# A graph layer on one core: the third sums table is cleared in the first four steps of SyncE's loop

### What does this kernel compute?

```python
h = relu(layernorm(x))                       # 3125 x 160
s, v = h[:, :64], h[:, 64:].reshape(N, 32, 3)
skip_s, skip_v = s @ W_skip0, v @ W_skip1    # per component
s, v = s @ W_nl0, v @ W_nl1
sh1 = sqrt(3) * edge_attr_3 / norm(edge_attr_3)
w0, w1, w2, w3, w4 = split(relu(edge_attr_64 @ W_fc1) @ W_fc2)
xs, xv = s[dst], v[dst]                      # gathered per edge
tp = concat(w0*xs, w3*dot(xv, sh1), (w1*xs) x sh1, w2*xv, w4*cross(xv, sh1))
agg = segment_sum(tp, src) / 32              # added up per node
out_s = agg[:, :96] @ W_out_s + skip_s
out_v = agg[:, 96:] @ W_out_v + skip_v
x + concat(silu(out_s[:, :64]), sigmoid(out_s[:, 64:]) * out_v)
```

### What was edited?

Each of the four clears of the third sums table is issued at the head of one of the first four steps of SyncE's loop over the blocks. Before, each followed one of the first four stores of the node table. Number, size and target of the clears stay, and so does every wait.

```diff
@@ -308,7 +308,6 @@
                 sp.wait_ge(rows_ready, tt.stop)
                 sp.wait_ge(thirds_ready, c + 1 if c + 1 < STEPS else len(QUADS))
                 sp.dma_start(table_d[:, tt, :], node_out[:, tt, NODE_ROWS:NODE_ROWS + F]).then_inc(table_out, 16)
-                clear(2, ZERO_RUNS[c:c + 1])
             for to, at, n in ((0, NODE_SKIP, SO), (SO + V, 0, 2 * V), (SO, NODE_ROWS + F, V)):
                 sp.dma_start(sums_d[0][:, :, to:to + n], node_out[:, :, at:at + n]).then_inc(skip_out, 16)
             def gather_rows(b):
@@ -333,6 +332,7 @@
             sp.wait_ge(table_out, 16 * STEPS)
             sp.wait_ge(skip_out, 16 * 3)
             for b in range(BLOCKS):
+                clear(2, ZERO_RUNS[b:b + 1])
                 if b + 1 < BLOCKS:
                     load_from(b + 1, (b + 1) % 2)
                 if b + 2 < BLOCKS:
```

### What did one profiled run look like?

The page is one execution under the profiler, slowest core; times in us unless marked ns, Lnnn a source line. Parts: engine busy times, 40 slices in busy tenths (PEclk is TensorE's granted clock), DMA queues, the critical chain, the costliest instruction groups (busy, mean ns, idle before and its releaser), DMA issues.

```text
span 1422.0 us, 26047 instructions
## 1 busy us (share of the span) xinstructions
PE 950.6 (67%) x5648; PEld 789.7 (56%) x5648; DVE 885.7 (62%) x3693; ACT 431.5 (30%) x839; POOL 1069.6 (75%) x830
## 2 busy tenths in 40 slices
PE   7124766757757778677775766768757577588953
PEld 4123655646646557565664645647646466477742
DVE  7503766655657467576666656646667656479945
ACT  5001333323333233232333323323323233244431
POOL 1773878888788878788878887777788787788880
PEclk9555887877877768778688887876878767779986
DMA  9521555545444445445545454454455454556657
GB/s 355 133 65 50 80 104 79 94 90 79 100 81 80 101 78 102 80 80 103 78 82 100 81 102 78 81 97 77 87 93 81 101 79 82 98 77 96 108 53 273
DMA packets 124075, 139.89 MB, mean 98 GB/s; under 512 B 34241, under 2 KB 99585, under 8 KB 123970
## 3 DMA queue, kind: packets, MB, share of 16 engines
q0 software_dynamic: 79296, 74.04, 36.5%
q1 hardware_dynamic: 44674, 64.92, 14.4%
HBM read 86.24 MB, written 52.66 MB: 98 GB/s over the span
## 4 chain that ended last, share of the span: by engine, by line
PE 38%; another core or an unknown queue 22%; issue 15%; DMA 9%; DVE 6%; POOL 6%; ACT 3%; ACTq 0%; DVEq 0%; POOLq 0%; SPq 0%
PE o_ps L523 13%; PE d_ps L538 8%; PE t_ps L507 8%; PE w_ps L491 6%; DMA sums<-spare,add_idx 5%; DMA sums<-to_add,add_idx 4%; POOL sums L406 3%; PE hid_ps L472 2%; POOL turn_space L388 2%; DVE products_space L834 1%; POOL rows L388 1%; DVE products_space L805 1%; ACT pT L631 1%; ACT to_add L652 1%
## 5 line engine op out<-in xcount | busy, mean ns | idle before, releaser
L523 PE MATMUL o_ps<-w,pT 128*128 128x96 f32 (+1 forms) x2496 | 381.1, 301 | 116.4 <-issue 90.6
L523 PEld LDWEIGHTS o_ps<-w,pT 128*128 128x128 f32 (+1 forms) x2496 | 352.7, 214 | 158.1 <-issue 140.2
L406 POOL DMA_INDIRECT sums<-to_add,add_idx x208 | 331.6, 1594 | 93.2 <-issue 77.4
L406 POOL DMA_INDIRECT sums<-spare,add_idx x208 | 329.4, 1584 | 73.8 <-issue 59.2
L538 PE MATMUL d_ps<-msg,same 128*128 128x192 f32 x832 | 214.0, 389 | 192.3 <-ACT to_add L652 69.1
L640 ACT ACTIVATE msg<-o_ps 128x448 f32<-128x448 f32 x208 | 113.4, 545 | 631.7 <-remote 390.2
L507 PE MATMUL t_ps<-w,products_space 128*128 128x128 f32 (+1 forms) x1248 | 237.4, 315 | 96.7 <-DVE products_space L834 49.3
L538 PEld LDWEIGHTS d_ps<-msg,same 128*128 128x128 f32 x832 | 165.1, 229 | 236.4 <-issue 199.7
L847 DVE TENSOR_TENSOR radial<-msg,rhat 128x192 f32<-128x192 f32 x208 | 73.3, 353 | 306.3 <-ACT msg L640 183.6
L507 PEld LDWEIGHTS t_ps<-w,products_space 128*128 128x128 f32 (+1 forms) x1248 | 170.9, 161 | 129.6 <-issue 83.4
L631 ACT ACTIVATE pT<-t_ps 128x512 f32<-128x512 f32 (+1 forms) x312 | 185.9, 596 | 176.4 <-remote 81.2
(11 more groups left out here) (96 smaller groups left out, 841.7 us busy)
## 6 DMA issues: line engine op xcount, KB each, us to landing
from_row<-nodes_row SPq DMA_DIRECT2D x52, 512.0 KB
ef<-edge_t SPq DMA_DIRECT2D x52, 256.0 KB
turn_space<-node_table SPq DMA_DIRECT2D x768, 0.6 KB
spare<-node_table SPq DMA_DIRECT2D x768, 0.6 KB
turn_space<-sums SPq DMA_DIRECT2D x9, 480.0 KB, 5.7
sums<-zeros SPq DMA_DIRECT2D x6, 672.0 KB, 9.4
sums<-to_add,add_idx POOLq DMA_INDIRECT x208
sums<-spare,add_idx POOLq DMA_INDIRECT x208
```

The costliest lines, as they stand in the source:

```text
L406: pool.indirect_dma_start(sums[t], bass.IndirectOffsetOnAxis(ap=add_idx[:, 2 * v + h, j:j + 1], axis=0), to_add[2 * v + h][:, j, :], None, ...
L523: ins = nc.tensor.matmul(o_ps[m][:, base + oc:base + oc + n], pT[c][u % 2][:, cols], w[0:ROWS[c], wc:wc + n], start=(q == 0 and c == 0), s ...
```

### How fast was the old version?

| what | value |
|---|---|
| median of 3 executions | 1410.08 us (1408.35 to 1417.88) |
| profiled execution, its own time | 1423.85 us |
| profiled execution, span | 1422.0 us |
| granted TensorE clock, mean | 0.764 of full speed |
| busy: TensorE matmul | 950.6 us (67%) |
| busy: VectorE | 885.7 us (62%) |
| busy: ScalarE | 431.5 us (30%) |
| busy: GpSimd | 1069.6 us (75%) |
| moved by DMA over the span | 98 GB/s |

### Faster or slower?

The edit cost 2.4% of the run time.

The changed kernel takes 1445.32 us (median, 1442.96 to 1449.16), the kernel before 1410.38 us in the same comparison: 34.9 us more, a ratio of 1.0244 with a 95% interval of 1.0224 to 1.0263. It is slower. The profiled execution of the change took 1449.43 us, with a span of 1447.6 us; its mean granted TensorE clock was 0.771. The profiled execution of before (span 1422.0 us) was one of its longer ones, so the spans differ by 25.6 us only.

A forecast was written before the change was run, and what follows sets the result against it. GpSimd was taken to bound the kernel from its first addition on. 1410 us plus 38 us for the later first addition, minus 4 us made good, gave 1444 us, range 1425 to 1456.

The forecast's parts named there:

- GpSimd bounds the kernel: From the first addition into the sums tables on, GpSimd sets the time; a later first addition moves the end almost one for one.
- GpSimd's occupied time, 1327 of 1422 us: Whole kernel before: 1069.6 us busy plus 830 instructions times 0.31 us ahead of each, 257 us, gives about 1327 us.
- Small waits: GpSimd's short idle times in the kernel before; with the tail of the kernel they were given the remaining 39 of 95 us.
- the 36 us that it set aside before the first gather: Start of the kernel before: 36 of the 95 us in which GpSimd was counted as not occupied.
- the first addition waits for all nine clears: GpSimd's first addition waits for every table's clears; the third table's last, behind three gather bunches, lands at 179 us before corrections.
- The time of that addition, near 176 us: GpSimd's first addition: 179 us less some 3 us of earlier start, near 176 us, 38 us later than before.
- The third bunch of row gathers: In SyncE's loop, before the last clear: about 15 us instead of 22.80 with GpSimd standing still, ending near 174 us.
- The clear: The third table's last clear, at SyncE's fourth step: some 5 us, at most the page's 9.4, giving 179 us.
- The 3 us by which everything was to start sooner: Before the first gather at 36.08 us: about 2.5 MB fewer writes may start everything some 3 us sooner.
- GpSimd makes good about 4 us of the delay: After the late first addition: a backlog of finished groups spares GpSimd small waits, recovering perhaps 4 us.
- The other case, about 1400 us: If clears and table stores slowed the 78 us first bunch, SyncE's loop starts early: about 1400 us; faster by over 1%: 0.04.

### Why was the prediction right, and where it was off?

**The main cause.** The kernel got 34.9 us slower because GpSimd starts its first addition 38.2 us later (175.89 instead of 137.70 us). That addition waits until all nine stores of zeros have landed, and the change put the last of them behind three bunches of row gathers in SyncE's loop. In lightened kernels on another chip, with part of TensorE's products left out, the change cost 35.9 us over the kernel before lightened in the same way, for a first addition 38.4 us later. There, making GpSimd's first addition wait 42.6 us longer, with every clear left at its old place, cost 36.8 us.

**That GpSimd bounds the kernel, so that a later first addition moves the end almost one for one:** right on the chip of the comparison, where 38.2 us of delay became 34.9 us. It is not the whole truth. The prediction counted GpSimd's occupied time, 1327 of 1422 us, and did not look at the end of the pipeline that makes the sums. In the trace of before the last sums came only 17 us ahead of the last addition, and the chain that ended last ran for 38% of the span through TensorE and for 6% through GpSimd, so the two limits lay close together. Small waits had more room than the sum gave them: the 36 us that it set aside before the first gather hold about 6 us of GpSimd's own work, which the 1327 us count already, and between 180 and 1340 us GpSimd waited for 15 us. On two other chips, where the kernel before took 1450.5 and 1453.6 us, the pipeline was the later end: on the first of these a first addition at 172.9 us, with no clear moved, took 0.9998 (0.9962 to 1.0035) of the time before. That the comparison ran on a chip on which GpSimd's end is the later one was luck, as the prediction had not checked it.

**That the first addition waits for all nine clears, the last of them issued at the head of SyncE's fourth step:** right. The trace after names a store of zeros as what ended the 59.91 us of idle time before it. With only the fourth clear moved, GpSimd's first addition started at 176.13 us, as late as with all four. The Trainium skill states, in "DMA: Bandwidth & Descriptors", section "Anatomy of one DMA — SWDGE (gpsimd) path", that DMA engines do not wait on semaphores: the wait is made by the sequencer that issues, before it hands the transfer out. The trace agrees: GpSimd issued nothing between 115.98 us, the end of its last gather before the additions, and 175.89 us, and its next gathers stood behind the eight additions of the first block.

**The time of that addition, near 176 us:** right to 0.1 us, which is luck in part, as two misses cancel. The third bunch of row gathers took 14.75 us, and 15 was said. The clear needed 3.4 us from its issue, and 5 was said, with the page's 9.4 us as the most, though that is a median of six. The 3 us by which everything was to start sooner, with 2.5 MB less to write in the node stage, were mis-sized the other way: the first gather came 1.1 us sooner and the third bunch 1.4 us.

**That GpSimd makes good about 4 us of the delay:** the size is right: 38.2 us of delay (by the profiles) became 34.9 us of loss (by the medians), so 3.3 us were made good. The pass from the first addition to the last is 14.3 us shorter in the profile after, but the profiled execution of before was 13 us longer than its median. The reason given, a backlog of finished groups that spares GpSimd small waits, is borne out: between 180 and 1340 us its waits went from 15 us before to none after. On a chip where the pipeline ends later they were 42 us with a first addition at 137.7 us, and 2 us with one at 172.9 us and no clear moved.

**The other case, about 1400 us, if the first bunch of row gathers had been slow because of the clears and stores ahead of it:** it did not come. With the clears gone from there that bunch took 77.69 us instead of 78.04.

**The time:** 1444 us was said, with a range of 1425 to 1456; 1445.32 us was measured.

### What carries over to other kernels?

Before a transfer is moved behind other work, look up who waits for its count: a semaphore shared by nine stores makes the first use of any table wait for the last store of all. Then read two ends, that of the engine that waits and that of the engines that feed it, from the last instruction of each; a delay costs nearly its full length only on the engine that ends later, and where the two ends lie close, 17 us in a span of 1422 us here, the answer may differ by chip. To test a suspected wait, delay the waiting instruction alone and leave every transfer where it was.

### What did the runs show of the hardware?

The kernel before took 1410.38 us on the first chip, 1453.55 and 1450.51 us on two others and 1411.32 us on the fourth, with nothing changed. On the fourth chip the mean granted TensorE clock of its executions lay at 0.774 to 0.791, on the third at 0.747 to 0.769. That fits a pipeline set by TensorE, but the execution of before profiled on the first chip took 1423.85 us at 0.764, and on the second chip, with times like the third's, its executions lay at 0.747 to 0.784. What makes the pipeline slower there was not tried and stays open.

The first bunch of 32 row gathers takes 78 us in both kernels, the second 15 us. It ends 9.5 and 11.7 us after the last of GpSimd's first gathers (127.0 us behind 117.5 us before; 127.7 us behind 116.0 us after), with the clears ahead of it or not. With GpSimd standing still, the third bunch takes 14.75 instead of 22.80 us. In these traces the slowness goes with GpSimd's gathers and not with its additions: the fourth bunch of the changed kernel ran beside GpSimd's first eight additions, from 175.93 us on, and took 15.15 us. Why was not tried.
